# A metaformer layer with routed experts on one core: which hidden blocks VectorE makes whole, and when blank rows are written

**Profile.** How to read it: one execution, slowest core, us unless ns; L and a number is a source line. 1 busy time by engine, 2 the same in 40 slices (tenths; PEclk the granted TensorE clock), 3 DMA queues, 4 the chain that set the end, 5 groups by cost and what they waited for, 6 DMA issues and landing times.

```text
span 937.9 us, 16346 instructions
## 1 busy us (share of the span) xinstructions
PE 813.4 (87%) x5707; PEld 602.1 (64%) x5707; DVE 704.3 (75%) x1705; ACT 609.6 (65%) x1027; POOL 264.6 (28%) x297
## 2 busy tenths in 40 slices
PE   5664668899999997999999999999999899898365
PEld 4554637788999986555555555555555888888354
DVE  5997956798889983588888788788865767767453
ACT  5887944662544452677777778787866777777233
POOL 3334045750365565001222111111222311211200
PEclk9886979899999998899999999999999999999775
DMA  6458828620242112834526263544252677765299
GB/s 193 136 175 219 199 81 250 212 81 1 80 127 77 68 62 62 245 117 139 155 106 218 64 229 93 172 133 133 76 176 60 231 249 250 257 227 189 74 384 349
DMA packets 67521, 148.87 MB, mean 159 GB/s; under 512 B 10278, under 2 KB 40090, under 8 KB 61424
## 3 DMA queue, kind: packets, MB, share of 16 engines
q1 hardware_dynamic: 47920, 98.34, 32.4%
q0 software_dynamic: 13648, 39.20, 14.1%
q10 hardware_dynamic: 5872, 10.29, 2.9%
HBM read 82.33 MB, written 69.60 MB: 162 GB/s over the span
## 4 chain that ended last, share of the span: by engine, by line
PE 58%; DVE 14%; DMA 6%; issue 6%; ACT 5%; POOL 1%; SPq 0%; ACTq 0%; POOLq 0%; DVEq 0%
PE banks L1569 17%; PE banks L1547 16%; PE banks L1479 6%; PE banks L1418 4%; DMA out_dram<-planar 4%; PE banks L1471 3%; PE banks L1584 2%; PE banks L1353 2%; PE banks L1345 2%; DMA w_raw<-in_w 2%; ACT y_rows L794 1%; DVE hi L979 1%; DVE h_hl L1245 1%; DVE y_rows L1286 1%; PE banks L1526 1%
## 5 line engine op out<-in xcount | busy, mean ns | idle before, releaser
L1569 PE MATMUL banks<-h_hl,w_hl 128*128 128x480 f16 (+1 forms) x1488 | 252.7, 308 | 9.4 <-DVE y L1262 9.2
L1547 PE MATMUL banks<-x_hl,w_hl 128*128 128x480 f16 (+1 forms) x1488 | 255.0, 308 | 6.1 <-DVE h_hl L1253 6.1
L619 POOL DMA_INDIRECT token_y<-y_rows,number x94 | 98.0, 1042 | 416.0 <-DVE y_rows L1286 401.2
L1245 DVE TENSOR_TENSOR h_hl<-h,h_hl 128x480 f16<-128x480 f32 (+1 forms) x218 | 115.5, 530 | 110.6 <-ACT h L772 108.0
L1569 PEld LDWEIGHTS banks<-h_hl,w_hl 128*128 128x128 f16 x1488 | 135.0, 98 | 92.8 <-DVE h_hl L1253 9.3
L1547 PEld LDWEIGHTS banks<-x_hl,w_hl 128*128 128x128 f16 x1488 | 136.0, 98 | 79.2 <-issue 8.9
L770 ACT ACTIVATE h_hl<-banks,unit_all 128x480 f16<-128x480 f32 x128 | 96.1, 751 | 73.4 <-PE banks L1547 71.7
L772 ACT ACTIVATE h<-banks,unit_all 128x480 f32<-128x480 f32 x128 | 95.2, 744 | 0.0
L770 ACT ACTIVATE h_hl<-banks,unit_free 128x192 f16<-128x192 f32 x120 | 61.6, 513 | 34.6 <-PE banks L1547 15.2
L607 POOL DMA_INDIRECT slot_rows<-ut,slot x56 | 59.7, 1066 | 70.5 <-DVE slot L1102 57.4
L1479 PE MATMUL banks<-wv,fc 128*128 128x256 f32 x288 | 72.7, 384 | 0.0
(11 more groups left out here) (187 smaller groups left out, 1541.5 us busy)
## 6 DMA issues: line engine op xcount, KB each, us to landing
w_hl<-w_kept SPq DMA_DIRECT2D x30, 1024.0 KB, 5.0
w_raw<-in_w SPq DMA_DIRECT2D x16, 1024.0 KB, 6.6
w_kept<-w_hl SPq DMA_DIRECT2D x16, 1024.0 KB, 9.3
slot_rows<-ut POOLq DMA_DIRECT2D x8, 1590.0 KB, 15.0
work<-in_x SPq DMA_DIRECT2D x18, 512.0 KB, 3.8
token_y<-ut POOLq DMA_DIRECT2D x6, 1536.0 KB, 7.3
y_in<-token_y SPq DMA_DIRECT2D x18, 512.0 KB, 11.5
out_dram<-planar ACTq DMA_DIRECT2D x18, 512.0 KB, 6.5
```

What stands on the lines that cost most here:

```text
L619: pool.indirect_dma_start(out=token_y[:, :], out_offset=bass.IndirectOffsetOnAxis(number[s % KEEP][0:tile_p, j:j + 1], 0), in_=y_rows[s % ...
L1245: dve.tensor_tensor(lo_part, whole, hi_part, ALU.subtract).then_inc(h_lo, 1)
L1547: last = pe.matmul(o, w1_hl[b][:, wp, u, f * P:(f + 1) * P], x_hl[s % 2][:, xp, u, 0:width(s)], start=n == 0, stop=n == 5)
L1569: last = pe.matmul(banks[:, 3 + u, 0:width(s)], w2_hl[b][:, wp, f, u * P:(u + 1) * P], part[:, hp, 0:width(s)], start=f == 0 and wp + hp = ...
```

**Starting point.**

| | before |
|---|---|
| median of 3 runs | 940.18 us (939.38 to 942.52) |
| the profiled execution's own time | 939.72 us |
| its span | 937.9 us |
| mean granted TensorE clock | 0.941 of full speed |
| PE busy | 813.4 us (87%) |
| DVE busy | 704.3 us (75%) |
| ACT busy | 609.6 us (65%) |
| POOL busy | 264.6 us (28%) |

**Reference program.**

```python
x = x + conv_part(_ln_c(x))              # frequency filter, query gate, value: x is (1, 256, 96, 96)
t = _to_tokens(x)                        # 9216 tokens x 256
h = _ln_t(t)
# routed feed-forward, E = 8 experts, 1440 places each
idx = argmax(softmax(h @ gate_w + gate_b)); prb = its probability
pos = place of the token within its expert;  kept = pos < 1440
buf = zeros(E, 1440, 256).at[idx, pos].set(h, mode='drop')
hmid = relu(buf @ w1 + b1)               # 256 -> 1024 per expert
ybuf = hmid @ w2 + b2                    # 1024 -> 256
t = t + nan_to_num(ybuf[idx, pos] * prb * kept)
```

**Patch.**

`SHARED` holds the numbers of the blocks, counted from zero, for which VectorE makes the unrounded layer in the tiles' steps. It was blocks 1 and 2 and is now 4 and 5; ScalarE makes blocks 1 and 2 instead, and the number of such blocks stays two. The last two of the eight slot blanks and the small one for the rows behind the slots were issued between the powers of the stage of waves (`k` of 2, 4 and 6). Now the small one goes out in the first stage at its chunk `NCH - 5`, and the two directly behind the six others. The amount written is the same.

```diff
-SHARED = (1, 2)
+SHARED = (4, 5)
...
             def blank_rows(k, m, over):
+                if k == NCH - 5:
+                    pool.dma_start(slot_rows[SLOTS:ROWS, :].rearrange("(p r) c -> p r c", p=P),
+                                   blank[:, :, :].broadcast_to([P, (ROWS - SLOTS) // P, ROW])).then_inc(blanks, 16)
                 if k == NCH - 3:
                     pool.wait_ge(x_turned, NCH - 2)
                 if k >= NCH - 3:
                     blank_slots(k - (NCH - 3))
...
-            for q in range(3, SLOTS // P // BLANK - 2):
+            for q in range(3, SLOTS // P // BLANK):
                 blank_slots(q)
...
-            def last_blanks(k, m, over):
-                if k in (2, 4):
-                    blank_slots(SLOTS // P // BLANK - 2 + k // 4)
-                if k == 6:
-                    pool.dma_start(slot_rows[SLOTS:ROWS, :].rearrange("(p r) c -> p r c", p=P),
-                                   blank[:, :, :].broadcast_to([P, (ROWS - SLOTS) // P, ROW])).then_inc(blanks, 16)
-
-            unrolled(NCH, 2, [(0, power), (0, blank_tokens), (0, last_blanks)])
+            unrolled(NCH, 2, [(0, power), (0, blank_tokens)])
```

**Forecast.** The prediction took TensorE's waits for VectorE in the tiles' steps and GpSimd's stop in the stage of waves as the limits: 940.2 - 13.5 - 6 = 920.7 us. It predicted 921 us, 913 to 931.

**After the run.** The kernel now needs 2.5% less time.

The changed kernel took 916.61 us as the median (915.47 to 917.9); the kernel before 939.78 us. The ratio is 0.9749, with a 95% interval of 0.9724 to 0.9773: 2.5% faster. The span fell from 937.9 to 914.2 us, by 23.7 us.

A forecast was written before the change was run, and what follows sets the result against it.

The forecast's parts named there:

- The tiles' steps: Tiles' steps: plain subtractions for blocks two and three let y start about 0.9 us earlier, 15 times, 13.5 us.
- Both waits of TensorE that the reading named: Tiles' steps: TensorE waits for VectorE's remainder of block two and copy of y, 5.0 + 7.7 us in all.
- That blocks five and six would cost little on VectorE: Tiles' steps: the dearer pair goes where VectorE idled 0.80 to 0.99 us, so little comes back.
- The blanks, forecast as 6 us: Stage of waves: sending two blanks and the small one earlier leaves less queued at GpSimd's stop; counted as 6 us.
- The late power: Stage of waves: the power after GpSimd's 10.1 us stop comes at 162.29, not 153.1 us, 9.2 us late.
- The earlier blanks drain while no engine needs a load: Blanks sent ahead of the stage of waves: they drain while no engine needs a load; no size given.
- Less is queued there: GpSimd's stop at 151.12 us: with two blanks and the small one sent earlier, less is queued; whole removal unsure.

**Why the prediction was right, and where its reasons were not.**

The main cause of the measured outcome is the tiles' steps: with only the choice of blocks changed the kernel took 927.5 instead of 941.8 us, 14.3 us less, which is the larger part of the 20.8 to 23.2 us of the whole change. The rest comes from the blanks: with some of them sent earlier, GpSimd no longer stood 10.1 us in the issue of a transfer in the stage of waves. Forecast were 921 us, 913 to 931, and 916.6 us were measured: both parts gave more than their terms in the first pair of traces, the steps 14.7 us for 13.5 and the blanks 9.0 us for 6.

**The tiles' steps, forecast as 0.9 us in each of 15, 13.5 us in all: right, a little small.** The reading was that VectorE is late with its copy of the experts' output y, because the two dearer blocks (two and three) stand in its order between the guard, the operations that replace values which are not finite, and y. Measured: y starts 0.93 us behind the transpose of the next rows instead of 1.93 us, and the period fell from 9.92 to 8.91 us. The experts' steps gave 14.7 us in all. The forecast put the whole gain between the guard and y. In the changed kernel 0.65 us of it lie there (2.18 us from the start of the guard's last operation to y before, 1.53 us after, with a wait of 0.28 us for ScalarE in it), and the other 0.35 us come from the guard, which starts that much sooner against the transpose. In the kernel that gives VectorE no block at all, the whole 1.0 us lies between the two (757.87 to 759.05 us), and y starts 0.93 us behind the transpose as well. As to the numbers, two subtractions of 0.35 us in place of the 1.54 us from 787.30 to 788.84 us make 0.84 us and not 0.9. Both waits of TensorE that the reading named went: that for the remainder of block two has no row left, and that for y fell from 7.7 to 1.5 us. VectorE was busy only 109 of 161 us in this stretch, ScalarE 121; it was neither engine's sum that held TensorE, but what stood ahead of one operation in one engine's order.

**That blocks five and six would cost little on VectorE: right, and it can be said more sharply.** The change has two halves, taking blocks two and three away from VectorE and giving it five and six. With no block given to it at all the kernel took 920.5 us and the step 8.91 us, against 919.75 us and 8.91 us for the change on the same chip. So the second half is worth nothing that these runs can tell.

**The blanks, forecast as 6 us: 9.0 us in the first pair of traces, 3.9 us (a ratio of 0.9942 to 0.9972) with only the blanks moved.** This is the step that was mis-sized, and its reasons were in part wrong. That 6 lies between the two is luck: neither the full end of the stop nor the new wait for a table was in it.
- The late power was read rightly: in the trace before, the seventh power started at 162.29 us, and in the trace after at 153.36 us. The first load of rows for the experts came 9.0 us sooner. The 6 us were the stop's 9.2 us with a discount, as it might stay in part; it did not stay.
- "The earlier blanks drain while no engine needs a load" failed in every trace with the blanks moved, and cost nothing in one of them by a hair. The third piece of the tables for the waves was asked for near 127 us. In the first execution of the changed kernel the last early blank landed at 130.6 us and the piece at 130.8 us, 0.4 us before the wave that needs it could begin. Where the blanks drained more slowly the last landed at 135.5 and 140.8 us, and TensorE waited 5.3 and 8.5 us for that piece. This is the likely reason why the whole change is 0.9749 (0.9724 to 0.9773) of the time before in one pair of runs and 0.9795 (0.9771 to 0.9819) in another: the first load of rows came 2.9 us later in the second (364.7 against 361.8 us), the medians differ by 3.1 us, and the period of the steps was 8.91 us in both. The 3.9 us of the blanks by themselves fit too: on that chip the stop, seen with the blanks in their old places, was 12.3 us, and the new wait 8.5 us, which leaves an estimated 3.8 us.
- "Less is queued there" is not shown to be what removed the stop. With copies of the three moved transfers put back in their old places, to a tensor that nobody reads, the stage carried the same bytes and GpSimd had no stop; the kernel took 927.35 us in one run, with TensorE waiting 11.7 us for tables.

**What the stop is stays open.** It was seen in two traces, of the kernel before and of the kernel with only the choice of blocks changed. In both it began at 151.1 to 151.2 us, at the fifth transfer of the stage, with two in flight, and ended when all that GpSimd had in flight was down: its last blank landed at 160.8 us (issued at 146.76, 14.0 us) and the issue went on at 161.23 us; in the other at 163.0 and 163.48 us. Four small-pieced transfers sent ahead in the kernel before made it vanish. One idea was a list of pieces of fixed length, full after ten such transfers, so that the eleventh waits until all in flight has landed. Two places speak against it: with the four small transfers the eleventh went out at 134.93 us though one was in flight until 136.5 us, and with the copies the transfer near 149.8 us, where such a list would be full, did not stop either. No run shifted the stop's place without also delaying the waves, so the rule is not known.

The load of a table behind the blanks shows how two issuers share the transfers. These are the rows of the queues with the blanks moved alone (queue, kind: packets, MB, share of the 16 engines), q0 for GpSimd's blanks and q1 for SyncE's tables. From 128 to 132 us they name one queue only:

```profile
DMA packets 190, 0.75 MB, mean 188 GB/s; under 512 B 13, under 2 KB 13, under 8 KB 190
## 3 DMA queue, kind: packets, MB, share of 16 engines
q0 software_dynamic: 190, 0.75, 103.9%
```

From 133 to 138 us they name both:

```profile
q0 software_dynamic: 210, 0.84, 83.6%
q1 hardware_dynamic: 207, 0.19, 21.3%
```

SyncE's table, asked for at 126.8 us, got no packet until 133.1 us, while GpSimd's blanks had the engines full; that was 0.1 us behind the landing of the last blank but one, at 133.0 us. From then on its packets ran among those of the last blank. The Trainium skill ("DMA: Bandwidth & Descriptors", section "Queues, rings and completion order") has each transfer engine take turns between its queues, packet by packet. The trace agrees from 133.1 us on; for the 6.3 us ahead of that it does not, and no run shows why. The table took 11.5 us from issue to landing, at 138.3 us, 2.5 us ahead of the last blank, against 1.9 us when no blank was under way.

**What to carry to other kernels.**

When a busy engine waits for one operation of a helper that is idle a third of the time, look at what stands ahead of that operation in the helper's order: two blocks of 0.84 and 0.87 us instead of 0.35 us each there cost 1 us in every step of 9.9 us, and moving the dearer work to two blocks behind it, or to the other helper, was enough. Bulk writes that nobody needs yet are still paid for when they drain into the first small load of the next stage: place them by when the last one lands, with room for an execution that moves 201 GB/s instead of 233, and not by when they are issued. And when the worth of a part of a change is read from one pair of profiles, run that part alone, on another chip too, before its worth is written down: here 9.0 us became 3.9 us.

**What the runs showed of the hardware that was not expected.**

- The same blanks moved 233 GB/s in the first execution of the changed kernel, 219 and 216 GB/s in two on one chip, and 199 to 203 GB/s in four on another (96 to 120 us in each trace), while the step with the changed choice of blocks kept its period of 8.91 us within 0.01 us.
- GpSimd stood 10.1 and 12.3 us in the issue of a transfer with two in flight and went on 0.5 us after all its earlier ones had landed; elsewhere it issued with three to eight in flight and did not stand.
- Four transfers of 49 KB each (128 partitions, 12 pieces of 32 bytes) behind the blanks of the first stage moved the end of the queue to 136.5 us; without them it ended at 123.6 us on the same chip. Small pieces are not free because they hold few bytes.
- A load of 96 KB that SyncE issued at 126.8 us, behind two blanks of 1.6 MB that GpSimd had under way, got no packet for 6.3 us; it landed at 138.3 us, ahead of the last blank.
